# Softplus moved to VectorE, constants loaded first, and a causal convolution with two taps in each matmul

**Profile.** One profiled execution on the slowest core, in us unless ns is written; L12 is line 12 of the kernel. 1 busy time (PEld: TensorE's weight loads), 2 busy tenths in 40 slices (PEclk: granted clock), 3 DMA queues, 4 the chain that ended last, 5 costly groups with the idle time before them and its releaser, 6 DMA issues.

```text
span 2312.3 us, 88852 instructions; the slowest of 8 cores (2304.9 to 2312.3 us)
## 1 busy us (share of the span) xinstructions
PE 2081.8 (90%) x32731; PEld 1519.2 (66%) x33044; DVE 1347.8 (58%) x3018; ACT 1160.0 (50%) x2114; POOL 1524.2 (66%) x3085
## 2 busy tenths in 40 slices
PE   1489999999999999999999999999999999999985
PEld 0377666766766766676676667667667666767762
DVE  4145666656666566665666666666565666656653
ACT  0255555555555555555555555555555555555541
POOL 0366676676677677667667766766766676676652
PEclk9999999999999999999999999999999999999997
DMA  9300001101100110110110011011001001101000
GB/s 205 68 2 21 30 29 39 39 21 39 39 30 30 39 39 21 39 39 21 39 39 30 30 39 39 21 39 39 27 33 39 32 28 39 39 21 39 30 20 28
DMA packets 22819, 85.39 MB, mean 37 GB/s; under 512 B 4202, under 2 KB 4202, under 8 KB 21888
## 3 DMA queue, kind: packets, MB, share of 16 engines
q1 hardware_dynamic: 21312, 72.04, 8.8%
q0 software_dynamic: 1088, 7.67, 2.0%
HBM read 53.80 MB, written 33.55 MB: 38 GB/s over the span
## 4 chain that ended last, share of the span: by engine, by line
PE 28%; POOLq 22%; issue 20%; DVE 13%; ACT 7%; POOL 5%; another core or an unknown queue 2%; DVEq 2%; ACTq 1%; DMA 0%; SPq 0%
PE D L309 12%; PE D L300 6%; POOLq L969 4%; POOLq L945 3%; PE TR L325 3%; DVE st L721 3%; POOLq L971 3%; POOLq L943 3%; POOLq L961 3%; ACT hT L807 2%; DVE qt L695 2%; DVE gate L649 2%; ACT kvt L910 2%; DVE og L702 2%
## 5 line engine op out<-in xcount | busy, mean ns | idle before, releaser
L300 PE MATMUL D<-wf,hT 128*128 128x512 bf16 x1860 | 451.3, 384 | 19.6 <-issue 10.0
L802 ACT ACTIVATE hb<-xr,rs 128x1024 bf16<-128x1024 f32 x192 | 238.6, 1243 | 283.5 <-POOL rs L946 281.4
L300 PEld LDWEIGHTS D<-wf,hT 128*128 128x128 bf16 x2048 | 189.2, 99 | 194.8 <-issue 15.0
L309 PE MATMUL D<-hT,wg 128*128 128x128 bf16 x4096 | 249.7, 219 | 32.4 <-DVE gate L649 32.4
L309 PEld LDWEIGHTS D<-hT,wg 128*128 128x128 bf16 x4096 | 229.8, 98 | 66.5 <-issue 60.7
L309 PE MATMUL D<-hT,wq 128*128 128x128 bf16 x4096 | 252.8, 220 | 0.0
L836 ACT ACTIVATE EE<-PP 128x512 bf16<-128x512 f32 x256 | 152.7, 596 | 189.9 <-PE PP L378 169.2
L309 PEld LDWEIGHTS D<-hT,wq 128*128 128x128 bf16 x4096 | 234.1, 98 | 2.6
L300 PE MATMUL D<-wp,og 128*128 128x512 bf16 x899 | 214.8, 379 | 20.0 <-issue 20.0
L325 PE MATMUL TR<-ident_s,hb 128*128 128x128 bf16 x1536 | 120.0, 222 | 120.0 <-ACT hb L802 70.4
L636 DVE TENSOR_TENSOR xr<-xr,D 128x512 f32<-128x512 f32 x256 | 174.2, 680 | 80.5 <-PE D L300 80.2
(11 more groups left out here) (168 smaller groups left out, 4678.0 us busy)
## 6 DMA issues: line engine op xcount, KB each, us to landing
xr<-x SPq DMA_DIRECT2D x64, 512.0 KB, 3.4
out<-xr SPq DMA_DIRECT2D x64, 512.0 KB, 3.2
xr<-ffn_WT SPq DMA_DIRECT2D x5, 512.0 KB, 11.4
wq<-wqT POOLq DMA_DIRECT2D x1, 2048.0 KB, 27.2
wg<-wgT POOLq DMA_DIRECT2D x1, 2048.0 KB, 40.3
wp<-wpT POOLq DMA_DIRECT2D x1, 2048.0 KB, 53.5
dg<-ffn_WT SPq DMA_DIRECT2D x2, 512.0 KB, 12.9
wkv<-wkvT POOLq DMA_DIRECT2D x1, 1024.0 KB, 14.5
```

Of the source, the lines that this page charges most:

```text
L300: i = e.matmul(out=D[b][:, :], lhsT=act_T[:, cb, :], rhs=w[:, cb * C + nh * 512: cb * C + (nh + 1) * 512], start=(cb == 0), stop=(cb == 7))
L309: i = e.matmul(out=D[b][:, blk * 128:(blk + 1) * 128], lhsT=w[:, cb * width + (first + blk) * 128: cb * width + (first + blk + 1) * 128], ...
L802: e.activation(out=hb[k][:, :], in_=xr[n % XB][:, :], func=Act.Identity, scale=rs[k][:, 1:2], bias=rs[k][:, 2:3]).then_inc(s_hb[k], 1)
```

**Timings so far.**

| | before |
|---|---|
| median of 3 runs | 2312.56 us |
| profiled execution: its own time, its span | 2314.18 us, 2312.3 us |
| granted TensorE clock, all cores | 0.99 of full speed |
| busy: PE, PEld | 2081.8 us (90%), 1519.2 us (66%) |
| busy: DVE, ACT, POOL | 1347.8 us (58%), 1160.0 us (50%), 1524.2 us (66%) |
| DMA: bytes, mean rate | 85.39 MB, 37 GB/s |
| L318 (convolution) PE | 3072 matmuls, 207.4 us busy |

**Computes.**

```python
# q, k, v: projections followed by a causal depthwise convolution with K = 4 taps over time
def _short_conv(u, w):                       # u: (B, T, features), w: (features, 4)
    Tn, Kn = (u.shape[1], w.shape[1])
    up = jnp.pad(u, ((0, 0), (Kn - 1, 0), (0, 0)))
    return sum((w[:, j] * up[:, j:j + Tn, :] for j in range(Kn)))
q = _short_conv(x @ Wq.T, cwq)               # 1024 features
k = _short_conv(x @ Wk.T, cwk)               # 256 features
v = _short_conv(x @ Wv.T, cwv)               # 256 features
beta = jax.nn.sigmoid(x @ Wbeta.T + b_beta)  # 4 heads
g = jax.nn.silu(x @ Wgate.T)
gk = -jnp.exp(A_e) * jax.nn.softplus(x @ Wgk.T + dt_e)   # 4 numbers per token: log of the decay
def step(S, inp):                            # gated delta rule, per head, over T
    S = S * jnp.exp(gt)
    S = S + bt * (kt (vt - kt S))
    return (S, qt S / 8)
y = (rmsnorm(o) * g) @ Wproj.T
# layer: x += 0.5*ffn(ln(x));  x += attn(ln(x));  x += 0.5*ffn(ln(x))   (ffn is one 1024x1024 linear map)
```

**Patch.** Softplus leaves GpSimd for VectorE: 13 dependent operations on 128x4 tiles, each waiting for the semaphore of the one before, spread between the other work of a period; the power of -1 becomes a reciprocal, ScalarE adds a Relu, and gkh, gkl and beta are made on VectorE too. GpSimd keeps the two products Rh and Rl, now behind the reciprocal root of the third norm.

For the convolution SyncE sends, for each group of four blocks, four DMAs from `raw` to the new tile `taps`: feature half h of each block is laid onto partitions 0 to 63 as it is and onto 64 to 127 shifted by one token. One matmul with 128x64 weights then does two taps of 64 features; the two halves h write partitions 0 to 63 and 64 to 127 of D. There are 16 matmuls for each group, as before.

The six small constants go out first, on ScalarE's queue. GpSimd's weight loads wait for ffn_WT block 3 in place of 4, SyncE waits for wf before its loop, and x tiles are loaded two periods ahead and no longer as soon as a buffer is free.

```diff
-    m["cw"] = np.ascontiguousarray(cw.reshape(12, 128, 4).transpose(1, 0, 2).reshape(128, 48))
+    m["cw"] = np.ascontiguousarray(cw.reshape(12, 2, 64, 2, 2).transpose(4, 2, 0, 1, 3).reshape(128, 48))
-        dg = sb("dg", [128, 48 * 128], BF16)
+        dg = sb("dg", [128, 48 * 64], BF16)
+        taps = sb("taps", [128, 2, 12 * 131], BF16)
             def conv(kind, n, first):
+
                 b = open_group(kind, n)
+                e.wait_ge(s_taps[first], 64 * upto(n))
                 for blk in range(4):
-                    for j in range(4):
-                        i = e.matmul(out=D[b][:, blk * 128:(blk + 1) * 128],
-                                     lhsT=dg[:, ((first + blk) * 4 + j) * 128: ((first + blk) * 4 + j + 1) * 128],
-                                     rhs=raw[n % 2][:, first + blk, j:j + 128], start=(j == 0), stop=(j == 3))
+                    for pair in range(2):
+                        for h in range(2):
+                            col = (first + blk) * 4 + 2 * h + pair
+                            at = (first + blk) * 131 + 2 * pair
+                            i = e.matmul(out=D[b][h * 64:(h + 1) * 64, blk * 128:(blk + 1) * 128],
+                                         lhsT=dg[:, col * 64:(col + 1) * 64], rhs=taps[:, h, at:at + 128],
+                                         start=(pair == 0), stop=(pair == 1))
                 i.then_inc(s_dfull[b], 1)
+            def softplus(a, k):
+
+
+                if not live(a):
+                    return
+                if k == 0:
+                    e.wait_ge(s_zact, upto(a))
+                    i = e.tensor_scalar_add(out=spd[:, :], in0=ey[:, :], scalar1=2.0)
+                else:
+                    e.wait_ge(s_sp, 13 * a + k)
+                if k == 1:
+                    i = e.reciprocal(out=spr[:, :], in_=spd[:, :])
+                elif k == 2:
+                    i = e.tensor_tensor(out=spy[:, :], in0=ey[:, :], in1=spr[:, :], op=Alu.mult)
+                elif k == 3:
+                    i = e.tensor_tensor(out=spy2[:, :], in0=spy[:, :], in1=spy[:, :], op=Alu.mult)
+                elif k == 4:
+                    i = e.tensor_scalar_mul(out=spv[:, :], in0=spy2[:, :], scalar1=ATANH[5])
+                elif 5 <= k <= 9:
+                    i = e.scalar_tensor_tensor(out=spv[:, :], in0=spv[:, :], scalar=ATANH[9 - k], in1=spy2[:, :],
+                                               op0=Alu.add, op1=Alu.mult)
+                elif k == 10:
+                    i = e.scalar_tensor_tensor(out=spv[:, :], in0=spv[:, :], scalar=1.0, in1=spy[:, :],
+                                               op0=Alu.add, op1=Alu.mult)
+                elif k == 11:
+                    i = e.scalar_tensor_tensor(out=spv[:, :], in0=spv[:, :], scalar=2.0, in1=zr[:, :],
+                                               op0=Alu.mult, op1=Alu.add)
+                elif k == 12:
+                    i = e.tensor_tensor(out=gkf[:, :], in0=spv[:, :], in1=bgrow[:, 8:12], op=Alu.mult)
+                i.then_inc(s_sp, 1)
+
+            def decay_parts(a):
+                e.wait_ge(s_sp, 13 * (a + 1))
+                e.wait_ge(s_pb, upto(a - 1))
+                e.wait_ge(s_R, upto(a - 1))
+                e.tensor_copy(out=gkh[:, :], in_=gkf[:, :]).then_inc(s_gkh, 1)
+                e.tensor_scalar(out=beta[:, :], in0=thb[:, :], scalar1=1.0, scalar2=0.5, op0=Alu.add,
+                                op1=Alu.mult).then_inc(s_beta, 1)
+
+            def decay_rest(a):
+                e.wait_ge(s_gkh, upto(a))
+                e.tensor_tensor(out=gkl[:, :], in0=gkf[:, :], in1=gkh[:, :], op=Alu.subtract).then_inc(s_gk, 1)
@@ dve_program, the order of a period @@
                 if p == -1:
+                    e.wait_ge(ldm, 16 * 6)
                     for t in range(48):
-                        e.tensor_scalar(out=dg[:, t * 128:(t + 1) * 128], in0=ident[:, :], scalar1=cw[:, t:t + 1],
+                        e.tensor_scalar(out=dg[:, t * 64:(t + 1) * 64], in0=id2[:, :], scalar1=cw[:, t:t + 1],
                                         scalar2=None, op0=Alu.mult)
                     e.drain().then_inc(s_dg, 1)
+                softplus(a, 0)
                 if live(q):
                     s_level(q, 2)
+                softplus(a, 1)
                 if live(s):
                     t_of(s, 0)
+                softplus(a, 2)
+                if live(s):
                     u_of(s, 1)
+                softplus(a, 3)
                 if live(q):
                     s_level(q, 3)
+                softplus(a, 4)
                 if live(w):
                     residual("wp0", w, 0)
+                softplus(a, 5)
                 if live(s):
                     state(s, 1)
+                softplus(a, 6)
                 if live(q):
                     s_level(q, 4)
+                softplus(a, 7)
                 if live(w):
                     e.drain()
                     e.bn_stats(out=st["3"][:, 0:6], in_=xr[w % XB][:, 0:512])
                     residual("wp1", w, 1)
+                softplus(a, 8)
                 if live(q):
                     s_level(q, 5)
+                softplus(a, 9)
                 if live(w):
                     e.drain()
                     e.bn_stats(out=st["3"][:, 6:12], in_=xr[w % XB][:, 512:1024])
+                    softplus(a, 10)
                     stats("3", w)
+                else:
+                    softplus(a, 10)
+                softplus(a, 11)
+                softplus(a, 12)
@@ dve_program, later in the same period @@
                 if live(s):
                     t_of(s, 1)
+                if live(a):
+                    decay_parts(a)
+                if live(s):
                     e.wait_ge(s_ssqo, upto(s))
                     e.wait_ge(s_c, upto(s - 1))
                     e.tensor_scalar_add(out=vv[:, :], in0=SB[:, 384:400], scalar1=4.096e-14).then_inc(s_v, 1)
+                if live(a):
+                    decay_rest(a)
                 if live(q):
                     attn_of(q, 0)
@@ act_program @@
+            for name, t_sb in [("id2", id2), ("triI", triI), ("triA", triA), ("maskI", maskI), ("maskN", maskN),
+                               ("sel2", sel2)]:
+                e.dma_start(out=t_sb[:, :], in_=dr[name][:, :]).then_inc(ldm, 16)
+                    e.activation(out=zr[:, :], in_=z8[:, 0:4], func=Act.Relu)
                     e.activation(out=thb[:, :], in_=z8[:, 4:8], func=Act.Tanh, scale=0.5)
@@ gp_program @@
-            e.wait_ge(ldwf[4], 16)
+            e.wait_ge(ldwf[3], 16)
...
-            def softplus_of(a):
-                    e.wait_ge(s_zact, upto(a))
-                    d, r, y, y2, pl, gx = [t[:, :] for t in sp_]
-                    e.tensor_scalar(out=d, in0=ey[:, :], scalar1=2.0, scalar2=None, op0=Alu.add)
...
+            def spread_gk(a):
+                e.wait_ge(ldm, 16 * 6)
+                e.wait_ge(s_gk, upto(a))
+                e.wait_ge(s_pa, upto(a - 1))
+                e.tensor_tensor(out=Rh[:, :, :], in0=over_heads(maskI[:, :]), in1=hh(gkh[:, :]), op=Alu.mult)
+                e.tensor_tensor(out=Rl[:, :, :], in0=over_heads(maskI[:, :]), in1=hh(gkl[:, :]),
+                                op=Alu.mult).then_inc(s_R, 1)
...
-                if live(a):
-                    softplus_of(a)
                     rstd("3", w)
+                if live(a):
+                    spread_gk(a)
@@ sp_program @@
-            e.dma_start(out=xr[0][:, :], in_=dr["x"][0:TL, :]).then_inc(ldx[0], 16)
+            def load_x(n):
+                e.dma_start(out=xr[n % XB][:, :], in_=dr["x"][n * TL:(n + 1) * TL, :]).then_inc(ldx[n % XB], 16)
+
+            load_x(0)
             e.dma_start(out=brow[:, :], in_=dr["ffn_b"][:, :]).then_inc(ldb, 16)
-            for name, t_sb in [("id2", id2), ("triI", triI), ("triA", triA), ("maskI", maskI), ("maskN", maskN),
-                               ("sel2", sel2)]:
-                e.dma_start(out=t_sb[:, :], in_=dr[name][:, :]).then_inc(ldm, 16)
-            for n in range(1, min(XB, NT)):
-                e.wait_ge(s_wf, 2 * (n + 1))
-                e.dma_start(out=xr[n][:, :], in_=dr["x"][n * TL:(n + 1) * TL, :]).then_inc(ldx[n], 16)
-            for n in range(NT):
-                e.wait_ge(s_xo, n + 1)
-                e.dma_start(out=out_d[n * TL:(n + 1) * TL, :], in_=xr[n % XB][:, :]).then_inc(stored[n % XB], 16)
-                if n + XB < NT:
-                    e.wait_ge(stored[n % XB], 16 * (n // XB + 1))
-                    e.dma_start(out=xr[n % XB][:, :],
-                                in_=dr["x"][(n + XB) * TL:(n + XB + 1) * TL, :]).then_inc(ldx[n % XB], 16)
+            def spread_taps(kind, n, first, nth_raw):
+
+                e.wait_ge(s_raw, 3 * n + nth_raw)
+                e.wait_ge(s_halo, upto(n - 1))
+                if live(n - 1):
+                    e.wait_ge(s_dfull[bank_of(kind, n - 1)], nth(kind, n - 1) + 1)
```

(43 more changed lines are left out.)

**Predicted.** TensorE was taken to set the pace in the steady state; 2312 - 84 (convolution) - 38 (softplus off GpSimd) - 20 (start) + 40 (VectorE's extra work and the cc power) = 2210 us, range 2160 to 2270.

**After the run.** Faster: a run takes 3.1% less time than it did.

| | before | after |
|---|---|---|
| profiled execution, span of its slowest core | 2312.3 us | 2235.3 us |
| busy PE (the trace before lacks 313 of 33044 matmul records) | 2081.8 us (90%) | 2045.6 us (92%) |
| busy PE on the cores that have all records | 2115 to 2118 us | 2040 to 2046 us |
| busy DVE, ACT, POOL | 58%, 50%, 66% | 63%, 52%, 53% |
| DMA: bytes, mean rate | 85.39 MB, 37 GB/s | 136.95 MB, 61 GB/s |

The ratio of the times is 0.9693, 95% interval 0.9659 to 0.9727: about 2241 us against 2312 us, 71 us less. (The plain median of the changed kernel's four runs is 2272.2 us, because in two of them cores of one die ran at a lower granted clock; the ratio leaves those out.) In the two profiles the spans differ by 77.0 us: 4.5 us were gained before the first bg matmul, 72.2 us in the 63 periods between first and last, and the rest of the span is equal within 0.3 us.

What follows compares the result with a forecast made beforehand.

Steps and rivals of the forecast that it cites:

- TensorE sets the pace, so what is taken from it comes off the end: Steady state: TensorE stands still only 1.5 to 2 us of a 33.6 us period, so savings on its work or waits shorten the time.
- The convolution: TensorE's convolution groups: 16 matmuls take 0.44 us less, with halves side by side; three groups by 64 tiles give 84 us.
- Softplus off GpSimd: Third norm: GpSimd takes up statistics at once, removing most of TensorE's 0.70 us stand before the transposes; 0.6 by 64, 38 us.
- The charge of 40 us: VectorE's 16 extra short operations a period and the cc power behind a faster TensorE cost 0.6 us a period, 40 us.
- The start: GpSimd's first tile work, at 72.4 us after waiting 49.9 us for the last constant, is no longer held by it; 20 us.
- The strongest way to the other side: Copies to taps land later than 5.5 us allow, TensorE waits over 2 us a period: about 2340 us; slower by over 2%, 0.06.

**Why the prediction was right on the side and the range, and where its sum failed.**

The forecast was 2210 us, range 2160 to 2270; measured were about 2241 us against 2312 us. **The main cause of the 71 us is that softplus left GpSimd.** With the old convolution and softplus on VectorE the kernel took 2264.6 us, 48 us less than before; 45.6 us of it were gained in the 63 periods between the first and the last tile. With the new convolution and softplus still on GpSimd it took 2308.0 us, 4 us less, and only 3.1 us of them in the periods (8 us if cores with the same granted clock, 0.989, are compared). Both variants keep the earlier start. Together the two changes gained 72.2 us in the periods, 23.5 us more than the sum of what each gave by itself: the convolution is worth little on a kernel that is paced by GpSimd's chain, and 24 us of time once that chain is out of the way.

**"TensorE sets the pace, so what is taken from it comes off the end": this is the step that failed.** TensorE was busy 90% of the span (92% on the cores whose traces have all matmul records), but its few waits closed a loop. The chain of waits of the kernel before (start us, us, what), from one softplus's power to the next:

```profile
1000.89 1.07 POOLq L961
...
1008.92 0.20 POOL gkl L985
...
1013.75 0.58 ACT kvt L910
...
1021.12 0.68 DVE gate L649
...
1030.02 0.28 DVE Sbd L667
...
1032.60 0.22 DVE mv L630
...
1034.73 1.06 POOLq L961
```

It runs from softplus and its products on GpSimd (1000.5 to 1010.6 us of the trace) over GpSimd's root for norm 3 and the eviction kvt on ScalarE to TensorE's transposes, the gate, the state, the first norm's statistics, GpSimd's root for them and softplus again. An engine can be busy 90% and still be paced by its one stall a period: work taken from it off the loop only makes the stall longer. With the new convolution and softplus on GpSimd, TensorE's busy time fell by 53 to 65 us, its wait for kvt before the transposes of the third norm (the kvt stall) grew from 49.6 to 93.4 us, and the time fell by 4 us.

**The convolution, forecast 84 us.** The group's span did fall from 1.08 to 0.65 us, as that of the spread of cc (0.64 us), 16 matmuls of the same kind, had promised. But the span of a row holds the tail of the last matmul, which overlaps with what follows. Start to start, from the convolution to the next dense group or to the block behind it, the changed kernel took 0.23, 0.34 and 0.43 us less for the three groups ckv, cq0 and cq1 than the one with only the old convolution put back (1.65, 0.92 and 2.09 us became 1.42, 0.58 and 1.66), 1.00 us a period or 64 us. Half of that was lost again. From the transposes of the third norm, ahead of cq1, to the second half of the gate projection the mean over 59 periods was 7.61 us with the new convolution and 7.52 us with the old (core 1 of both): TensorE's wait before that gate half (the gate stall) took 0.37 us more, and cq1 began 0.14 us later behind the transposes. So the saving of cq1 did not count, and those of ckv and cq0 did. Over the whole span 24 us remained.

**Softplus off GpSimd, forecast 38 us.** The mechanism was right: GpSimd took up the third norm's statistics 0.4 us after they were there (1007.97 and 1008.40 us), not 3.4 us after, and the kvt stall fell from 49.6 to 1.9 us.

**The charge of 40 us for VectorE's extra work and for the power of the output norm (cc).** Here luck helped the total. What was given back was about 43 us: the gate stall grew by 33.8 us (32.4 to 66.2), and 0.14 us a period, 9 us, is the later start of cq1. The size was nearly right, its cause was wrong. Of the 33.8 us, 12.2 came with softplus's move (44.6 us with the old convolution) and 21.6 with the new convolution. The gate stall ends this chain (start us, us, what) of the changed kernel:

```profile
1080.24 0.69 DVE st L839
...
1081.07 0.22 DVE mv L636
...
1082.62 0.65 POOL rs L1019
...
1083.41 0.04 ACT hb L875
...
1083.54 1.02 issue
1084.56 0.58 ACT th L898
...
1085.23 0.70 DVE gate L655
...
1086.07 1.95 PE D L314 x32
```

It starts with the residual and statistics behind the first linear map's second half (f11), so nothing that TensorE saves after f11 can shorten it, and cq1 comes after f11. ScalarE's normalisation of 1.24 us (the 1.02 us "issue" is the rest of it) stands in it only because the tanh of the gate is programmed behind it. With these two ScalarE steps exchanged, and VectorE's softplus as it was, the stall fell to 17.0 us and the time to 2190.3 us. So the 16 short operations on VectorE were not what held the kernel. That exchange is worth 50 us, twice what the convolution gave. The cc power delayed TensorE by 1.0 us in all, as before (1.1 us).

**The start, forecast 20 us, measured 4.5 us.** The forecast took the named releaser, the last constant, for the cause. It was gone, and GpSimd's first operation moved from 72.4 to 32.0 us; but behind the drain that follows, the power started at 72.4 us in the changed kernel and at 75.9 us in the one before. Each time this is about 0.5 us after the load of wp (the output projection's weights), which GpSimd itself had issued, landed: 19.99 + 51.8 = 71.8 us after, 21.86 + 53.5 = 75.4 us before. With an extra add put between drain and power, the add was held until 70.6 us, 0.5 us after wp's landing at 70.1. With the loads of wg and wp issued later, the first power came at 46.6 us, after the load of wq, but the next one at 82.3 us, after wp. Of the 4.5 us, 3.6 are wp landing that much earlier; it was issued 1.9 us earlier. Even these 4.5 us are mostly a matter of which core was slowest: over the eight cores the median start of the first tile's bg matmuls (the small projection for beta and the decay) is 91.1 us before and 90.3 us after. So two causes held GpSimd to about the same moment, and removing one showed the other.

**The copies.** The strongest way to the other side was that they land too late. They landed 2.0 to 2.1 us after issue, where the prediction counted 5.5 us of room, with 51.56 MB more in the span, and TensorE waited 8.0 us for them in all, 5.4 us of it before 140 us.

**What stays open:** why a group with its halves in sequence takes 0.90 us and not 1.08; why cq1 begins 0.14 us later behind the transposes; and what of the gate stall comes from GpSimd's root for norm 2 taking 0.65 us in place of 0.27 in most periods.

**What to carry to other kernels.**

Before pricing a saving on the busiest engine, follow its one repeated stall backwards until it meets itself: if that loop doesn't pass through the work to be saved, most of the saving turns into a longer stall. When one stall is removed, look for the next chain that ends at the same engine, and at the order of steps on the engines off the critical path: the exchange of two neighbouring ScalarE steps gave 50 us. On GpSimd, look for large loads that it issues itself ahead of a drain on the path; issuing two of them later moved the wait here and did not shorten the time.

**What the runs showed of the hardware.**

- Matmuls with 128x64 weights whose outputs alternate between the two partition halves of PSUM run side by side. In the cq0 group 16 of them took 0.58 us start to start, 36 ns each, where 16 full ones took 0.92 us, 57 ns each: 1.6 times as fast, and both halves read different moving data. The Trainium skill, page "TensorEngine Tiling (Array Packing)", section "Theoretical Speedup", gives up to 2x for a small dimension of at most 64; the traces agree with that bound, with 1.6x. With the halves in sequence a group spanned 0.90 us against 0.65.
- A GpSimd operation behind a drain started only when the loads that GpSimd had issued were there: 0.2 to 0.6 us after the landing, in four kernels (the one before, the changed one, and it with two loads issued later and with an add behind the drain), at 46.6, 70.6, 72.4, 75.9 and 82.3 us. Operations ahead of the drain did not wait for the loads (they ran at 28.8 to 32.2 us and at 59.1 us). No run takes the drain away.
- GpSimd's 128x1 multiply for the root took 0.65 us in place of 0.26 where VectorE's bf16 qt multiply ran beside it, and ended with it. The changed kernel's timelines of DVE and POOL:

```profile
1049.84 0.76 DVE L744 TENSOR_TENSOR qt<-qc,EGb 128x512 bf16<-128x512 bf16 x2
```
```profile
1050.00 0.65 POOL L1019 TENSOR_SCALAR rs<-mv,rs 128x1 f32<-128x1 f32 x1 [0.17 <-issue]
```

  In another period, where the root was done first, the two qt multiplies took 1.23 us with GpSimd's products beside them, and 0.76 here. The Trainium skill, page "SBUF — State Buffer", section "SBUF: two separate sides", says that VectorE and GpSimd share a port pair that one of them holds for a whole instruction while the other waits, among others when a VectorE operation with two SBUF inputs meets a GpSimd operation that reads SBUF. The rows here agree with that: qt has two such inputs and ended at 1050.60 us, the root at 1050.65 us. No run varied it.
